# Edge network over a graph: transposed products from the node products, and another order of GpSimd's work

## The edit

The products in feature layout, `abT`, from which the variances are made, no longer come from two products of their own with the node data. The node products are now made with the centred weights alone, and `abT` is a transpose of their copy `ab` by TensorE. The factor `ge`, which was in the weights `w_ab`, is applied by a multiply on GpSimd before the split. The node products move from run 4 to run 1 of a quad on TensorE, the variances of quad k+1 are made in run 0 of quad k (before: in run 3 of quad k-1), and the variance copy and first guess follow at unit 2 of quad k (before: units 10 and 11 of quad k-1). GpSimd's order becomes Newton, message bias, deviations, selection, residual, normalisation, squares, split. The DMA queue issues the first `load_g` and `load_s` ahead of the store of `rT`.

```diff
@@ DMA queue @@
                 if (k + 1).exists():
+                    load_g(k + 1, 0)
                     store_std(k + 1)
+                    load_s(k + 1, 0)
                     store_rT(k + 1)
                     load_r(k + 1)
-                    load_g(k + 1, 0)
-                    load_s(k + 1, 0)
@@ GpSimd @@
             def split(k):
...
-                nc.gpsimd.tensor_copy(ab_hl[:, :, :, 0], ab[:]).then_inc(hi_done, 1)
+                nc.gpsimd.tensor_tensor(ab_s[:], ab[:], ge_s[:].unsqueeze(1).to_broadcast([128, 2, 2, D]),
+                                        ALU.mult).then_inc(ab_scaled, 1)
+                pool.wait_ge(ab_scaled, k.count())
+                nc.gpsimd.tensor_copy(ab_hl[:, :, :, 0], ab_s[:]).then_inc(hi_done, 1)
...
             def iteration(k):
                 if (k + 1).exists():
                     newton(k + 1)
-                    deviations(k + 1)
-                    select_weights(k + 1)
                 if (k - 1).exists():
...
                     node_bias(k - 1)
-                if (k + 2).exists():
-                    squares(k + 2)
+                if (k + 1).exists():
+                    deviations(k + 1)
+                    select_weights(k + 1)
                 if (k - 1).exists():
                     residual(k - 1)
                     normalise(k - 1)
                 if (k + 2).exists():
+                    squares(k + 2)
                     split(k + 2)
@@ ScalarE @@
                     if u == 3 and (k + 2).exists():
-                        copy_abT(k + 2)
-                    if u == 5:
-                        if (k + 1).exists():
-                            act.wait_ge(rT_full, (k + 1).count())
-                        if (k - 1).exists():
-                            copy_mT(k - 1)
-                        if (k + 1).exists():
-                            copy_rT(k + 1)
+                        copy_ab(k + 2, p[:])
+                    if u == 5 and (k - 1).exists():
+                        copy_mT(k - 1)
+                    if u == 9 and (k + 1).exists():
+                        copy_rT(k + 1)
...
                     if u == 11 and (k + 2).exists():
-                        copy_ab(k + 2, p[:])
+                        copy_abT(k + 2)
@@ VectorE @@
-                    if u == 2 and (k - 2).exists():
-                        finish(k - 2)
-                    if u == 10:
-                        if (k + 2).exists():
-                            dve.wait_ge(v_full, (k + 2).count())
+                    if u == 2:
+                        if (k + 1).exists():
+                            dve.wait_ge(v_full, (k + 1).count())
+                        if (k + 1).exists():
+                            variance(k + 1)
+                        if (k - 2).exists():
+                            finish(k - 2)
+                        if (k + 1).exists():
+                            first_guess(k + 1)
+                    if u == 9:
+                        if (k + 1).exists():
+                            dve.wait_ge(rT_full, (k + 1).count())
                         if (k - 1).exists():
                             node_sum(k - 1)
-                        if (k + 2).exists():
-                            variance(k + 2)
-                    if u == 11:
-                        if (k - 1).exists():
-                            node_stats(k - 1)
-                        if (k + 2).exists():
-                            first_guess(k + 2)
-                        if (k - 1).exists():
-                            dve.wait_ge(stats_done, (k - 1).count())
-                            node_mean(k - 1)
+                    if u == 10 and (k - 1).exists():
+                        node_stats(k - 1)
+                    if u == 11 and (k - 1).exists():
+                        dve.wait_ge(stats_done, (k - 1).count())
+                        node_mean(k - 1)
@@ TensorE @@
+            def transpose_products(k):
+                pe.wait_ge(ab_done, k.count())
+                for m in range(2):
+                    for a in range(2):
+                        last = nc.tensor.transpose(p[:, 256 * m + 128 * a:256 * m + 128 * a + 128], ab[:, a, m], ident)
+                last.then_inc(abT_full, 1)
...
                     if run == 0:
...
                         if old.exists():
                             node_output(old)
+                        if nxt:
+                            variances(k + 1, p[:, 256:384])
                     if run == 1 and two:
                         if old.exists():
                             pe.wait_ge(out_done, old.count())
...
-                        feature_products(k + 2)
+                        pe.wait_ge(ve_done, (k + 1).count())
+                        node_products(k + 2, p)
...
                     if run == 3:
                         if prev.exists():
                             pe.wait_ge(mT_done, prev.count())
+                            node_hidden(prev)
...
                         if nxt:
-                            pe.wait_ge(rT_done, (k + 1).count())
-                        if prev.exists():
-                            node_hidden(prev)
-                        if two:
-                            variances(k + 2, p[:, 256:384])
+                            transpose_r(k + 1, p[:, 256:384])
                     if run == 4 and two:
                         if prev.exists():
                             pe.wait_ge(h_read, prev.count())
-                        pe.wait_ge(ve_done, (k + 2).count())
-                        node_products(k + 2, p)
+                        pe.wait_ge(rT_done, (k + 1).count())
+                        transpose_products(k + 2)
```

More of the change, by code:

```diff
@@ L129, in build @@
         w1c = sb("w1c", [128, 2, D])
-        w_ab = sb("w_ab", [128, 2, D])
+        ge_s = sb("ge_s", [128, 2, D])
         w_h = sb("w_h", [128, D])
@@ L146, in build @@
         ab = sb("ab", [128, 2, 2, D])
+        ab_s = sb("ab_s", [128, 2, 2, D])
         ab_hl = sb("ab_hl", [128, 2, 2, 2, D], F32R)
@@ L201, in build @@
         ab_full, ab_done, hi_done, lo_done = sem("ab_full"), sem("ab_done"), sem("hi_done"), sem("lo_done")
+        ab_scaled = sem("ab_scaled")
         v_full, ve_done, y_done = sem("v_full"), sem("ve_done"), sem("y_done")
@@ L326, in split @@
                     pool.wait_ge(ab_stored, (k - 1).count(16))
-                nc.gpsimd.tensor_copy(ab_hl[:, :, :, 0], ab[:]).then_inc(hi_done, 1)
+                nc.gpsimd.tensor_tensor(ab_s[:], ab[:], ge_s[:].unsqueeze(1).to_broadcast([128, 2, 2, D]),
+                                        ALU.mult).then_inc(ab_scaled, 1)
+                pool.wait_ge(ab_scaled, k.count())
+                nc.gpsimd.tensor_copy(ab_hl[:, :, :, 0], ab_s[:]).then_inc(hi_done, 1)
                 pool.wait_ge(hi_done, k.count())
-                nc.gpsimd.tensor_tensor(ab_hl[:, :, :, 1], ab[:], ab_hl[:, :, :, 0].bitcast(F32),
+                nc.gpsimd.tensor_tensor(ab_hl[:, :, :, 1], ab_s[:], ab_hl[:, :, :, 0].bitcast(F32),
                                         ALU.subtract).then_inc(lo_done, 1)
@@ L453, in copy_abT @@
                     act.wait_ge(sq_done, (k - 1).count())
-                nc.scalar.activation(abT[:, 0], p[:, 0:256], ACT.Identity, bias=be1c_col[:])
-                nc.scalar.copy(abT[:, 1], p[:, 256:512]).then_inc(abT_done, 1)
+                left, right = p[:, 0:256], p[:, 256:512]
+                if k.c >= 2:
+                    left = left.rearrange("q (a r p) -> q a p r", a=2, r=16)
+                    right = right.rearrange("q (a j h) -> q a h j", a=2, h=2)
+                    dst = (abT[:, 0].rearrange("q (a p r) -> q a p r", a=2, p=8),
+                           abT[:, 1].rearrange("q (a h j) -> q a h j", a=2, h=2))
+                else:
+                    dst = abT[:, 0], abT[:, 1]
+                nc.scalar.activation(dst[0], left, ACT.Identity, bias=be1c_col[:])
+                nc.scalar.copy(dst[1], right).then_inc(abT_done, 1)
             def copy_ab(k, src):
@@ L460, in copy_ab @@
                     act.wait_ge(lo_done, (k - 1).count())
+                    act.wait_ge(abT_full, (k - 1).count())
                 nc.scalar.copy(ab[:].rearrange("q a m f -> q (a m f)"), src).then_inc(ab_done, 1)
@@ L464, in copy_rT @@
                 act.wait_ge(rT_full, k.count())
+                if (k - 2).exists():
+                    act.wait_ge(h_read, (k - 2).count())
                 if (k - 1).exists():
@@ L628, in _ @@
             link(nc.vector.tensor_scalar(w1c[:, 1], w1v[:, 1], mean[:, 1:2], 1.0 / 64, ALU.subtract, ALU.mult))
[L629 to L632, removed]
+            nc.vector.tensor_scalar(ge_s[:, 0], ge_r, 1 / R_SCALE, None, ALU.mult)
+            nc.vector.tensor_scalar(ge_s[:, 1], ge_r, 64 / R_SCALE, None, ALU.mult).then_inc(centred, 1)
             nc.vector.tensor_scalar(bge_s[:], bge_r, 1 / R_SCALE ** 2, None, ALU.mult)
@@ L660, in _ @@
             first_newton()
-            variance(Quad(1))
```

(65 more changed lines are left out.)

## What the kernel has to compute

```python
def _mlp(x, W1, b1, g, beta, W2, b2):
    h = x @ W1 + b1
    mu = jnp.mean(h, axis=-1, keepdims=True)
    var = jnp.var(h, axis=-1, keepdims=True)
    h = (h - mu) * jax.lax.rsqrt(var + 1e-5) * g + beta
    h = jax.nn.gelu(h, approximate=False)
    return h @ W2 + b2
edge_feat = jnp.concatenate([ei, ej], axis=-1)          # (128, 64, 64, 256)
edge_out = _mlp(edge_feat, We1, be1, ge, bge, We2, be2)
w = adjacency * (1.0 - jnp.eye(64))
messages = jnp.einsum('bij,bijd->bid', w, edge_out)
node_input = jnp.concatenate([x, messages], axis=-1)
return x + _mlp(node_input, Wn1, bn1, gn, bgn, Wn2, bn2)
```

## Baseline

| what | before |
|---|---|
| time, median of 3 runs (lowest to highest) | 729.96 us (729.48 to 732.33) |
| the profiled execution: its own time, and its span | 729.32 us, 727.1 us |
| busy: TensorE, VectorE, ScalarE, GpSimd | 96%, 90%, 83%, 65% |
| granted TensorE clock, mean | 0.981 of full speed |
| chain of waits, by engine | PE 82%, DVE 13%, DMA 2%, issue 2%, ACT 1% |
| one z (VectorE, L618, 16 in a quad), mean | 1216 ns |
| variance, finish, first guess (VectorE, L559, L608, L565), one each | 0.28, 0.41, 0.21 us |
| message bias on GpSimd (L386, L389), mean | 619 and 734 ns |
| landing of `rwa<-store_r`, two of them between 300 and 345 us | 1.7 and 3.5 us |
| GpSimd idle before L401, waiting for the node statistics | 174.1 us in all |

### One profiled run, no edit

One profiled execution on the slowest core, in us unless ns is written; L12 is line 12 of the kernel. 1 busy time (PEld: TensorE's weight loads), 2 busy tenths in 40 slices (PEclk: granted clock), 3 DMA queues, 4 the chain that ended last, 5 costly groups with the idle time before them and its releaser, 6 DMA issues.

```text
span 727.1 us, 25703 instructions
## 1 busy us (share of the span) xinstructions
PE 695.6 (96%) x10916; PEld 557.6 (77%) x10916; DVE 657.3 (90%) x811; ACT 604.0 (83%) x774; POOL 470.0 (65%) x832
## 2 busy tenths in 40 slices
PE   4599999999999999999999999999999999999995
PEld 3377887888888788887878887778888778888763
DVE  5789999999999999999999998999899999999994
ACT  4488888888888888889888888888888888888893
POOL 4836677666668766667866666876666776666612
PEclk9599999999999999999999999999999999999998
DMA  5867778776867876676777676777677687766720
GB/s 181 180 143 154 156 162 177 175 166 153 167 149 162 187 174 158 147 172 153 169 179 168 154 157 155 161 186 174 154 153 169 146 179 175 172 154 136 155 66 15
DMA packets 176306, 114.39 MB, mean 157 GB/s; under 512 B 54848, under 2 KB 165440, under 8 KB 176192
## 3 DMA queue, kind: packets, MB, share of 16 engines
q1 hardware_dynamic: 176192, 112.75, 69.3%
HBM read 81.27 MB, written 31.46 MB: 155 GB/s over the span
## 4 chain that ended last, share of the span: by engine, by line
PE 82%; DVE 13%; DMA 2%; issue 2%; ACT 1%; POOL 0%; SPq 0%; POOLq 0%
PE up L742 33%; PE msg L762 30%; DVE z L618 11%; PE p L723 4%; PE p L705 2%; PE p L706 2%; PE p L778 2%; PE p L779 2%; PE p L712 2%; PE p L710 2%; PE p L785 1%; PE p L791 1%; PE p L771 1%; DMA select<-in_pattern 1%; ACT g L493 1%
## 5 line engine op out<-in xcount | busy, mean ns | idle before, releaser
L618 DVE TENSOR_TENSOR z<-up,rwa 128x1024 f32<-128x1024 f32 x512 | 595.7, 1216 | 47.0 <-PE up L742 44.1
L493 ACT ACTIVATE g<-z 128x1024 f32<-128x1024 f32 x512 | 534.6, 1064 | 99.4 <-DVE z L618 90.3
L742 PE MATMUL up<-gmov,lsta 114*128 114x512 f32 x1024 | 302.8, 422 | 11.1 <-DMA lsta<-store_s 6.9
L762 PE MATMUL msg<-g,wsel 128*32 128x129 f32 x8192 | 266.6, 276 | 1.8 <-ACT ms L475 0.7
L742 PEld LDWEIGHTS up<-gmov,lsta 114*128 114x128 f32 x1024 | 182.8, 196 | 86.9 <-issue 35.4
L762 PEld LDWEIGHTS msg<-g,wsel 128*32 128x32 f32 x8192 | 213.4, 109 | 36.1 <-issue 22.0
L401 POOL TENSOR_TENSOR vpe<-mv,eps 128x2 f32<-128x2 f32 x32 | 6.2, 195 | 174.1 <-DVE mv L601 174.1
L345 POOL TENSOR_TENSOR nt<-nt,ve 128x128 f32<-128x128 f32 x93 | 42.8, 460 | 7.3
L329 POOL TENSOR_TENSOR ab_hl<-ab,ab_hl 128x512 fp32r<-128x512 f32 x32 | 41.4, 1293 | 2.6
L346 POOL TENSOR_TENSOR nt<-newton_c,nt 128x128 f32<-128x128 f32 x93 | 37.2, 401 | 7.3
L344 POOL TENSOR_TENSOR nt<-y 128x128 f32<-128x128 f32 x93 | 37.2, 400 | 4.9
(11 more groups left out here) (107 smaller groups left out, 675.6 us busy)
## 6 DMA issues: line engine op xcount, KB each, us to landing
gmov<-store_ab SPq DMA_DIRECT2D x64, 512.0 KB, 5.7
xin<-in_xw SPq DMA_DIRECT2D x32, 576.0 KB, 7.0
store_ab<-ab_hl SPq DMA_DIRECT2D x32, 512.0 KB, 3.6
gmov<-store_ab SPq DMA_DIRECT2D x64, 256.0 KB, 6.1
store_s<-s_hl SPq DMA_DIRECT2D x32, 256.0 KB, 2.6
lsta<-store_s SPq DMA_DIRECT2D x128, 64.0 KB
out_x<-outs SPq DMA_DIRECT2D x32, 128.0 KB, 3.9
store_r<-rT SPq DMA_DIRECT2D x32, 64.0 KB, 1.8
```

What stands on the lines that cost most here:

```text
L493: nc.scalar.activation(g[:, slot, :, 0:D], z[:, slot], ACT.Gelu).then_inc(g_done, 1)
L618: nc.vector.tensor_tensor(z[:, u % Z_RING], up[k.unit(u) % U_RING][:], rv.unsqueeze(2).to_broadcast([128, TILES, D]), ALU.mult).then_inc(z ...
L742: last = nc.tensor.matmul(up[n % U_RING][:, 4 * par:4 * par + 4, :].rearrange("q t f -> q (t f)"), selector[:, h], gmov[pair][0:K_ROWS, 2 ...
L762: last = nc.tensor.matmul(msg[32 * c:32 * c + 32, 0:D + 1], ws[:, at0:at0 + 32], g[:, u % Z_RING, tile, 0:D + 1], start=(u % 8 == 0 and tl ...
```

## A guess before measuring

The loop through late statistics, std and r was taken to bind at likeliest 22.2 us against 21.37 us per quad: 0.8 us for each of 30 quads, 730 + 24 = 754 us; predicted 752 us, range 722 to 776 us.

## Timing with the edit

The edit cost 9.8% of the run time.

| | before | changed |
|---|---|---|
| median (lowest to highest) | 729.9 us (729.48 to 732.33) | 801.68 us (797.03 to 805.95) |
| ratio to before, with 95% interval | | 1.098 (1.094 to 1.102) |
| profiled execution: span | 727.1 us | 804.2 us |
| period of a quad, from the first to the last of 30 issues of the r load (L270, L272) | 21.43 us | 23.64 us |
| granted TensorE clock, mean | 0.981 | 0.969 |

Slower by 72 us, where 22 us had been forecast. The period is (766.0 - 80.4) / 29 = 23.64 us against (684.9 - 63.3) / 29 = 21.43 us; 31 times the difference is 68.5 us, nearly all of it. So the loss sits in every quad.

The account below looks back on a forecast made before the run.

Parts of the forecast that it names:

- The loop from unit 0 of a quad, over the late statistics, std and r, to unit 0 of the next closes above 21.37 us and z of unit 0 waits for r: Quad-to-quad path through z, variance, Newton, bias, std and r transfers: 21.8 to 23.6 us, carried by VectorE's wait for r.
- 22.2 us per quad, so 752 us, at most 776 us: Likeliest loop time per quad, 0.8 us more for each of 30 quads; 752 us predicted, range 722 to 776 us.
- The compute on GpSimd: GpSimd's part of the loop: Newton and deviations 8.3 us, with the message bias between them 1.4 us.
- the low end of the sum: Loop from unit 0 to unit 0 of the next quad with an undisturbed r load of 1.7 us: 21.8 us.
- The high end of the sum: Loop from unit 0 to unit 0 of the next quad with a disturbed r load of 3.5 us: 23.6 us.
- a slow r load: Last transfer of the loop, the load of r: 3.5 us if disturbed, 1.7 us if not.
- What is given up is the head start of the statistics: Newton steps, begun late in the quad before, now wait for the variance copied after z of unit 2.
- GpSimd's extra multiply has room: The added multiply on GpSimd fits, as that engine is 65% busy.
- TensorE saves 0.42 us per quad, 12.7 us in all: On TensorE two 0.43 us products go, four transposes come at 0.22 us a pair; about 717 us if nothing else binds.

## Looking back

### Why the prediction was wrong

**What makes the kernel slower** is the order in which the one DMA queue is issued: with it one quad takes some 23.6 us, where it took 21.4 us, because a chain of transfers closes late. The change puts the first gmov load (the node products, from DRAM), which can start only after z of unit 7, ahead of the store of std, and the store of r behind the two std loads. So there is a loop from quad to quad. In one quad of the changed kernel it was: z of units 0 to 7 9.8 us, gmov issue to landed std store 7.1 us, two std load issues 1.3 us, r store 3.6 us, r load and the start of z of unit 0 of the next quad 1.9 us, together 23.8 us. The average over the run is 23.64 us, before it was 21.43 us. Shown: this reordering alone, in the kernel before, took 798.3 us, against 801.7 us for the whole change and 729.8 us for the kernel before. Moving only the r store ahead of the std loads, with all else of the change kept, took 763.9 us. The order is enough for the loss, but it is not the only fault: the changed kernel with the whole old order took 938.4 us, for the reason given below.

**"The loop from unit 0 of a quad, over the late statistics, std and r, to unit 0 of the next closes above 21.37 us and z of unit 0 waits for r": held.** z's idle time that the r load ends is 97.4 us, and the chain of waits goes through each of the named steps. Slower was forecast and came. But it is not the only loop: the one by gmov above, which the prediction does not name, takes as long.

**"22.2 us per quad, so 752 us, at most 776 us": wrong; this is the step that failed.** The compute on GpSimd was sized right (9.6 us against 9.7). The transfers were not: the std store was priced at 2.6 us and the r store at 1.8 us, their landings in the kernel before, where each was issued with no gmov load still in flight. The gmov load that the change puts ahead of the std store was put at nothing. In the new order the two stores stand behind the gmov and std loads, and their medians are 3.4 and 2.7 us: 0.8 + 0.9 = 1.7 us, which takes the low end of the sum, 21.8, to 23.5; measured 23.64. The high end of the sum, 23.6 us, met the measured period by luck, as it came from a slow r load (3.5 us), and the r load landed in 1.8. And the stated range did not follow from the sum: 23.6 us would be (23.6 - 21.37) x 30 = 67 us more, about 797 us, while the range ended at 776 us.

By the Trainium skill, "DMA: Bandwidth & Descriptors", section "Queues, rings and completion order", the descriptors of one ring on a DMA engine are consumed in ring order, though a later one may finish its write before an earlier one. The traces fit the first part: the earlier the std store was issued behind the gmov load, the longer it took, 2.6 us with no gmov load in flight, 3.4 us in the changed kernel, and 5.5 us with the new order alone in the kernel before. Loads and store sharing the bandwidth might look alike here, and no run tells the two apart.

**"What is given up is the head start of the statistics": true, but a second cause, and not one that the measured time hangs on alone.** The variance and first guess one unit earlier in the changed kernel took 809.8 us, no better: the std store was issued earlier and just waited longer behind gmov. With the statistics as early as before and only the queue reordered it was still 798.3 us. But the lateness is real: the changed kernel with the old queue order took 938.4 us. There the queue waited 206.1 us for the late std (77.4 us in the kernel before), the gmov load stood behind it, and TensorE stood still for 5 us in a quad. The two halves of the change do not add up. The queue order alone and the rest of the change alone each make the kernel slower; together they cost about as much as the queue order alone, as the late statistics and the late gmov load reach the std store at nearly the same time.

**"GpSimd's extra multiply has room": held.** Without it the kernel took 804.2 us, and GpSimd's wait for the first guess grew by 44.4 us, where the multiply had cost 41.5 us.

**"TensorE saves 0.42 us per quad, 12.7 us in all": never seen.** TensorE is 4% of the chain of waits in the changed kernel, so what it saves becomes idle time. No kernel was run with the transposed products and without the late statistics, so whether they would give 717 us alone stays open. With the r store moved alone the kernel was still 34 us above the kernel before, and TensorE's waits before its first products of a half quad, 29.9 us in 29 waits from 100 to 700 us against 1.4 us before, go with nearly all of it; that they end with the std load is inferred from the queue, not shown.

### What to carry to other kernels

A transfer's landing time belongs to its place in the queue, not to the transfer alone (the same std store took 2.6 to 5.5 us here): before a small store is put behind a large load, add what is left of the load, and look at what the load itself waits for. Where a value goes to DRAM and back within one period of a pipelined loop, write the loop out from use to next use, with every hop, and compare it with the period; an engine's saving is worth nothing once that loop is the longer. And when making a step earlier changes nothing, look at what it shares with the next hop before looking for a slower step.

### What the runs showed of the hardware

- The landing of the 256 KB std store was 2.6 us (median) with no gmov load in flight, and 3.4, 4.5 and 5.5 us when issued some 4.0, 2.3 and 1.4 us after the first of two gmov loads of 512 and 256 KB. In all three cases it was 6.9 us (median) from that gmov issue to the landed store.
- The 64 KB r store took 1.8 us alone and 2.7 to 3.9 us behind two 64 KB std loads whose issue had just ended, though all three together move only 192 KB. By the Trainium skill, "DMA: Bandwidth & Descriptors", section "Latency and other measured facts", there is a fixed cost of some 2 us in a DMA. The lone store's 1.8 us, its data included, are a little less than that.
- After some 5 us without products TensorE's clock was at 0.52 of full speed over the next 4 us, near its 1.2 GHz level, and six products took 2.90 us in place of 1.60 us. After 2.14 us without products, with the r store moved alone, the same six took 1.64 us, at a clock of 1.00 from 436 to 440 us.
